# Reordering the last two blocks and rewriting the 64-token mixer of a graph attention and slice attention kernel

**Profile.** How to read it: one execution, slowest core, us unless ns; L and a number is a source line. 1 busy time by engine, 2 the same in 40 slices (tenths; PEclk the granted TensorE clock), 3 DMA queues, 4 the chain that set the end, 5 groups by cost and what they waited for, 6 DMA issues and landing times.

```text
span 1034.9 us, 18877 instructions
## 1 busy us (share of the span) xinstructions
PE 945.8 (91%) x5941; PEld 724.4 (70%) x5941; DVE 739.5 (71%) x1497; ACT 681.4 (66%) x1121; POOL 205.1 (20%) x139
## 2 busy tenths in 40 slices
PE   3949999999999999999999999999999966758998
PEld 2935567777777777777777777777777633648998
DVE  2999357687787869687786969687786763563665
ACT  1537579878888888878888888878888734000221
POOL 0035002032231313032131313032131231000000
PEclk9859999999999999999999999999999968556999
DMA  9648979999999999999999999999998251321994
GB/s 269 244 163 300 350 286 400 398 374 406 386 390 405 384 407 386 410 384 405 389 387 405 383 407 386 409 385 402 391 389 315 75 183 53 117 87 41 294 291 146
DMA packets 130451, 328.05 MB, mean 317 GB/s; under 512 B 8409, under 2 KB 46681, under 8 KB 130417
## 3 DMA queue, kind: packets, MB, share of 16 engines
q1 hardware_dynamic: 102960, 301.81, 76.7%
q10 hardware_dynamic: 27456, 25.81, 7.4%
HBM read 302.44 MB, written 25.17 MB: 317 GB/s over the span
## 4 chain that ended last, share of the span: by engine, by line
PE 67%; DVE 19%; issue 7%; ACT 3%; ACTq 2%; POOL 1%; DVEq 0%; POOLq 0%
PE acc L906 36%; PE pair L906 12%; PE tp L979 8%; PE pST L906 5%; DVE r L1546 4%; PE tp L1210 3%; DVE mask L1317 2%; DVE lg L1548 2%; DVE r L1554 2%; ACT adjT L821 2%; DVE vst L1276 1%; PE tp L906 1%; PE tp L1034 1%; ACTq L693 1%; DVE xst L1270 1%
## 5 line engine op out<-in xcount | busy, mean ns | idle before, releaser
L821 ACT ACTIVATE adjT<-tp 128x1024 fp32r<-128x1024 uint8 x512 | 493.3, 1034 | 90.6 <-PE acc L906 61.5
L906 PE MATMUL acc<-adjT,ghi 128*128 128x512 f32 x1024 | 434.5, 424 | 14.4 <-ACT adjT L821 10.5
L906 PE MATMUL acc<-adjT,glo 128*128 128x512 f32 x1024 | 403.4, 394 | 0.0
L1317 DVE TENSOR_SCALAR mask<-adj 128x2048 uint8<-128x2048 int32 x256 | 338.0, 1330 | 62.0 <-PE tp L979 60.1
L906 PEld LDWEIGHTS acc<-adjT,ghi 128*128 128x128 f32 x1024 | 193.6, 189 | 77.0 <-ACT adjT L821 24.7
L906 PEld LDWEIGHTS acc<-adjT,glo 128*128 128x128 f32 x1024 | 194.3, 190 | 35.2 <-issue 3.6
L979 PEld LDWEIGHTS tp<-identb,mask 128*128 128x128 bf16 x2048 | 117.7, 99 | 75.1 <-issue 62.3
L979 PE MATMUL tp<-identb,mask 128*128 128x128 bf16 x2048 | 160.0, 222 | 2.1 <-DVE flag L1407 2.1
L615 POOL TENSOR_TENSOR sw<-es,r 128x1024 f32<-128x1024 f32 x32 | 82.2, 2569 | 198.7 <-DVE r L1555 198.7
L900 ACT ACTIVATE inw<-tp 128x512 f32<-128x512 f32 x32 | 19.1, 597 | 95.1 <-PE tp L1210 95.1
L589 POOL TENSOR_TENSOR c<-c,expo 128x8 f32<-128x8 f32 x16 | 26.2, 1638 | 269.3 <-ACT c L747 269.3
(11 more groups left out here) (303 smaller groups left out, 950.9 us busy)
## 6 DMA issues: line engine op xcount, KB each, us to landing
adj<-in_adj_dram SPq DMA_DIRECT2D x128, 2048.0 KB, 11.2
slice_weights_scratch<-sw ACTq DMA_DIRECT2D x16, 1024.0 KB, 12.3
swl<-slice_weights_scratch SPq DMA_DIRECT2D x8, 1024.0 KB, 5.9
inT<-slice_weights_scratch SPq DMA_DIRECT2D x8, 1024.0 KB, 6.0
xs<-in_x_dram SPq DMA_DIRECT2D x16, 256.0 KB, 10.8
xin<-in_x_dram ACTq DMA_DIRECT2D x16, 256.0 KB, 14.7
x_scratch<-x ACTq DMA_DIRECT2D x16, 256.0 KB, 10.1
out_dram<-lg SPq DMA_DIRECT2D x16, 256.0 KB, 3.6
```

The source lines that it names most:

```text
L821: act.activation(adjT[:, n % NAT, :], tp8[m % NTP][:, n % GPM, :], ACT.Copy, bias=-FLOOR)\
L906: return pe.matmul(out_ap, lhsT, rhs, start=start, stop=stop)
L1317: ts(mask[:, h % NMB, :, :], adjb[q % NBUF].rearrange("p (a h j) -> p a h j", a=TA, h=MPQ)[:, :, h % MPQ, :], 0, FLOOR, ALU.is_gt, ALU.add ...
```

**Starting point.**

| | before |
|---|---|
| time, median of 3 runs | 1033.96 us (1031.89 to 1034.19) |
| the profiled execution | 1036.61 us, span 1034.9 us |
| PE busy | 945.8 us (91%) |
| DVE busy | 739.5 us (71%) |
| ACT busy | 681.4 us (66%) |
| POOL busy | 205.1 us (20%) |
| mean granted TensorE clock | 0.937 |

**Reference program.**

```python
x = x + gnn(layernorm(x), adj)            # x 8192 x 128, adj 8192 x 8192 int32, about 8 edges a row
x = x + ffn(layernorm(x))
# gnn: h from a hyperbolic map of x; att = softmax(where(adj > 0, e, -9e15)); h' = att @ h; elu, maps, sigmoid
# ffn: 8 heads of 64
sw  = softmax((xm @ W_slice.T + b_slice) / temp)          # slice weights, 8192 x 8 x 64
st  = einsum('bhnc,bhng->bhgc', fx, sw) / (sw.sum(2) + 1e-5)   # 64 slice tokens of 512
ot  = hydra(st)                                           # the mixer, on 64 tokens
out = einsum('bhgc,bhng->bhnc', ot, sw) @ out_w.T + out_b
# hydra(u):
z, xBC, dt = split(u @ in_w.T)                            # 512, 640, 2 x 8 (forward and backward)
dt  = softplus(dt + dt_bias); xBC = silu(conv3(xBC) + conv_b); x, B, C = split(xBC)
y   = shifted forward scan + shifted backward scan        # h = h*exp(-dt*exp(A_log)) + dt*B*x; y = C.h
y   = (y + x * repeat(x @ fcD_w.T + Dp, 64)) * silu(z)
out = y * rsqrt(mean(y*y) + 1e-5) * norm_w @ out_w.T
```

**Patch.** The two loops of empty groups become straight lists on every engine, in an order by need. The loads of the mixer's weights wait until the masks have left the adjacency buffers that they go into, no longer for the last product. Some tiles of the last block have buffers of their own (`x1n_late`, `lg_late`, `es_late`, `r8_late`, `late_pair`). In the mixer silu becomes half times (1 + tanh), the third tap and the bias of the convolution go to ScalarE, the forward and the backward direction share one tile of 128 partitions, the product for dt comes first and that for z after the scan's inputs, the D term is computed once per head and spread by a small product, norm_w is folded into the output weights as they are turned, and the output product runs on the values before the root mean square scale, which is applied behind it. The small masks and zeros are made by GpSimd in `prepare_mixer`, ahead of the last roots. The products on 64 tokens that need 16 matmuls go through a helper `tall`. The diff, cut:

```diff
-CHAIN_B = 7
-
-(F_UT, F_SILU, F_DTEXP, F_AD, F_ZEXP, F_XA, F_SEG, F_M, F_YQ, F_YN, F_OT, F_MO) = range(1, 13)
+CHAIN_B = 5
+
+(F_UT, F_DT, F_BC, F_SBC, F_AD, F_CB, F_XB, F_SX, F_XS, F_FC, F_M, F_YQ, F_OT, F_MO) = range(1, 15)
+(P_SN, P_U, P_DT, P_BC, P_X, P_SEG, P_CB, P_XT, P_FC, P_Z, P_FE, P_Y, P_MS, P_OUT, P_MO) = range(1, 16)
+(A_AE, A_DT, A_BL, A_BT, A_XL, A_XT, A_SEG, A_Z) = range(1, 9)
 NFB = 4
-NFW = 18
+NFW = 15
...
+        def turned_rows(e):
+
+            return acc[:, :] if isinstance(e, int) and e == NSB - 1 else pL[:, :]
+
+        def normed(e):
+
+            return x1n_late if isinstance(e, int) and e == NSB - 1 else x1n
+
+        def softmax_buffers(e, a):
+
+            last = isinstance(e, int) and e == NSB - 1 and a == 1
+            return (lg_late, es_late, r8_late) if last else (lg, es, r8)
+
+        def logit_banks(e, a):
+
+            late = isinstance(e, int) and (e == NSB - 2 or e == NSB - 1 and a == 1)
+            return late_pair if late else pair[:, :]
...
-                sp.wait_ge(s_mask, NM * NSB)
-                sp.wait_ge(s_mm, NG * NSB)
+                sp.wait_ge(s_mask, NM * NSB - (NQ - 6) * MPQ)
...
-                    sp.wait_ge(s_fp, 5)
+                    sp.wait_ge(s_fp, P_Z)
...
+                pool.tensor_scalar(cw[:, 0:KC, :], cw[:, 0:KC, :], 0.5, None, ALU.mult).then_inc(s_fg, 1)
+                pool.tensor_scalar(cw[0:NS, KC:6, :], cw[0:NS, KC:6, :], 0.5, None, ALU.mult).then_inc(s_fg, 1)
+                pool.tensor_scalar(cb[:, 0:KC], cb[:, 0:KC], 0.5, None, ALU.mult).then_inc(s_fg, 1)
+                pool.tensor_scalar(cb[0:NS, KC:6], cb[0:NS, KC:6], 0.5, None, ALU.mult).then_inc(s_fg, 1)
+                pool.memset(xb[:, :, 0:2], 0.0).then_inc(s_fg, 1)
...
+                d, e = NSB - 2, NSB - 1
+                deviation(d)
+                keep_factor(d)
+                norm_roots(e)
+                pool.memset(x1n_late[:, :, 0], 1.0).then_inc(s_x1c, 1)
+                prepare_mixer()
+                sigmoid_roots(e)
+                slice_weights(d, 0)
+                deviation(e)
+                keep_factor(e)
+                slice_weights(d, 1)
+                slice_weights(e, 0)
+                slice_weights(e, 1)
...
-                for n in range(NG):
-                    second(NSB - 2, n)
-                    first(NSB - 1, n)
-                store_sw(NSB - 2)
-                for n in range(NG):
-                    second(NSB - 1, n)
-                    for k in turned_at(n):
-                        copy_turned(k)
-                store_sw(NSB - 1)
+                d, e = NSB - 2, NSB - 1
+                turned_next = iter(range(len(TURNED)))
+
+                def copies(k):
+
+                    for _ in range(k):
+                        copy_turned(next(turned_next))
+                copy_acc(e, False)
+                store_x1(d)
+                load_x(e)
+                copy_x1nH(d)
+                exp_means(e)
+                copies(2)
+                square_elu(e)
+                exp_logits(d, 0)
+                copies(4)
+                sigmoid(e)
+                copies(1)
+                exp_logits(d, 1)
+                exp_norm(e)
+                copies(len(TURNED) - 7)
+                store_x1(e)
+                store_sw(d)
+                copy_x1nH(e)
+                exp_logits(e, 0)
+                exp_logits(e, 1)
+                store_sw(e)
...
-            act.activation(Ae[0:G, :], Ae[0:G, :], ACT.Exp).then_inc(s_fa, 1)
-            fa(F_SILU, xg[:, 0:KC, :], xa[:, 0:KC, :], ACT.Exp, scale=-1.0)
-            act.activation(xg[0:NS, KC:6, :], xa[0:NS, KC:6, :], ACT.Exp, scale=-1.0).then_inc(s_fa, 1)
-            fa(F_DTEXP, dts[0:G, 2, :], dts[0:G, 1, :], ACT.Exp)
-            fa(F_ZEXP, sgz, zT, ACT.Exp, scale=-1.0)
-            fa(F_SEG, EF[0:G, :], EF[0:G, :], ACT.Exp)
-            act.activation(EB[0:G, :], EB[0:G, :], ACT.Exp).then_inc(s_fa, 1)
+            act.activation(Ae[:, :], Ae[:, :], ACT.Exp).then_inc(s_fa, 1)
+            act.wait_ge(s_fd, F_DT)
+            act.activation(dts[:, 2, :], dts[:, 1, :], ACT.Exp).then_inc(s_fa, 1)
+
+            def last_tap(p, chunks):
+
+                for c in chunks:
+                    last = act.activation(xa[0:p, c, :], xb[0:p, c, 2:], ACT.Identity,
+                                          scale=cw[0:p, c, 2:3], bias=cb[0:p, c:c + 1])
+                last.then_inc(s_fa, 1)
+            act.wait_ge(s_fd, F_BC)
+            act.wait_ge(s_fg, 17)
+            last_tap(NS, range(KC, 6))
+            act.wait_ge(s_fd, F_SBC)
+            act.activation(xg[0:NS, KC:6, :], xa[0:NS, KC:6, :], ACT.Tanh).then_inc(s_fa, 1)
+            act.wait_ge(s_fd, F_XB)
+            last_tap(P, range(KC))
+            act.wait_ge(s_fd, F_SX)
+            act.activation(xg[:, 0:KC, :], xa[:, 0:KC, :], ACT.Tanh).then_inc(s_fa, 1)
+            act.wait_ge(s_fp, P_SEG)
+            act.activation(E2, tpf[2], ACT.Exp).then_inc(s_fa, 1)
+            act.wait_ge(s_fp, P_Z)
+            act.activation(sgz, tpf[3][:, 0:KC * G].rearrange("p (c g) -> p c g", g=G), ACT.Tanh, scale=0.5)\
+                .then_inc(s_fa, 1)
...
-                for n in range(NG):
-                    second(NSB - 2, n, NSB)
-                    first(NSB - 1, n)
-                for n in range(NG):
-                    second(NSB - 1, n, NSB)
-                    for k in turned_at(n):
-                        turn(k)
+                d, e = NSB - 2, NSB - 1
+                turned_next = iter(range(len(TURNED)))
+
+                def turns(k):
+
+                    for _ in range(k):
+                        turn(next(turned_next))
+                aggregate(e)
+                turn_x1n(d)
+                turns(2)
+                logits(d, 0, e)
+                turns(2)
+                logits(d, 1, e)
+                turns(10)
+                slices(d, 0)
+                slices(d, 1)
+                turns(len(TURNED) - 14)
+                turn_x1n(e)
+                slices(d, 2)
+                slices(d, 3)
+                logits(e, 0, NSB)
+                logits(e, 1, NSB)
+                for a in range(TA):
+                    slices(e, a)
...
-            mm(pST[:, :], zeros[:, :], WcH[:, :].bitcast(F32), start=False, stop=True).then_inc(s_st, 1)
+                mm(pST[:, :], zeros[:, :], WcH[:, :].bitcast(F32), start=False, stop=True).then_inc(s_st, 1)
+
+
+            def tall(bank, weights, rhs):
+
+                for c in range(KC):
+                    for k in range(KC):
+                        last = mm(bank[:, c * G:(c + 1) * G], weights(k, c), rhs[:, k, :], k == 0, k == KC - 1)
+                return last
 
             pe.wait_ge(s_ftc, len(TURNED))
             pe.wait_ge(s_std, 1)
             pe.wait_ge(s_fr, 2)
-            mm(pW[:, :], first_row[:, :], STacc[:, :]).then_inc(s_fp, 1)
+            half_rows = lambda h: slice(h % 2 * 64, h % 2 * 64 + 64)
+            half_cols = lambda h: slice(h // 2 * G, (h // 2 + 1) * G)
             for h in range(H):
-                r = (h % 2) * 64
-                last = mm(pL[r:r + 64, (h // 2) * G:(h // 2 + 1) * G], wfT[:, h * HD:(h + 1) * HD],
-                          STacc[:, h * G:(h + 1) * G])
+                last = mm(pW[half_rows(h), half_cols(h)], first_row[:, 0:HD], STacc[:, h * G:(h + 1) * G])
             last.then_inc(s_fp, 1)
+            for h in range(H):
+                last = mm(pL[half_rows(h), half_cols(h)], wfT[:, h * HD:(h + 1) * HD], STacc[:, h * G:(h + 1) * G])
+            last.then_inc(s_fp, 1)
 
             pe.wait_ge(s_fd, F_UT)
-            for c in range(KC):
+            for i in range(2):
+                a = DIP - 2 * H + i * H
                 for k in range(KC):
-                    last = mm(pST[:, c * G:(c + 1) * G], inT[:, k, DI + c * P:DI + (c + 1) * P], uT[:, k, :],
-                              k == 0, k == KC - 1)
+                    last = mm(pW[i * G:(i + 1) * G, 256:256 + H], uT[:, k, :], inT[:, k, a:a + H], k == 0, k == KC - 1)
+            last.then_inc(s_fp, 1)
             for c in range(2):
                 a = 2 * DI + c * NS
                 for k in range(KC):
                     last = mm(acc[0:NS, c * G:(c + 1) * G], inT[:, k, a:a + NS], uT[:, k, :], k == 0, k == KC - 1)
             last.then_inc(s_fp, 1)
-            for k in range(KC):
-                last = mm(tpf[0][0:G, 0:2 * H], uT[:, k, :], inT[:, k, DIP - 2 * H:DIP], k == 0, k == KC - 1)
+            tall(pST, lambda k, c: inT[:, k, DI + c * P:DI + (c + 1) * P], uT).then_inc(s_fp, 1)
+
+            pe.wait_ge(s_fd, F_AD)
+            pe.wait_ge(s_fg, 17)
+            mm(tpf[2], Mbd[:, :], a2[:, :]).then_inc(s_fp, 1)
+            pe.wait_ge(s_fd, F_CB)
+            for i in range(2):
+                last = mm(pW[i * G:(i + 1) * G, 264:264 + G], xa[0:NS, KC, :], Csh[0:NS, i * G:(i + 1) * G])
             last.then_inc(s_fp, 1)
-            for c in range(KC):
-                for k in range(KC):
```

(254 more changed lines are left out.)

173 lines of the change are left out of this document (92 added, 81 removed).

**After the run.** Run time went down by 2.2%.

The changed kernel takes 1010.25 us (median of 4 runs, 1009.62 to 1010.42) against 1033.85 us before (1031.89 to 1034.19): ratio 0.9776, 95% interval 0.9762 to 0.9789. That is 23.6 us less. The profiled executions took 1036.61 and 1009.62 us, with spans of 1034.9 and 1007.9 us, so the traces have 27.0 us to account for.

What follows compares the result with a forecast made beforehand. The prediction held that one chain, with no engine full, sets the end from the adjacency's last product to the mixer's result. It summed 1034 - 8 (tail) - 17 (mixer) = 1009 us, range 1000 to 1018.

Steps and rivals of the forecast that it cites:

- Mixer, forecast 17 us: Mixer, some 64 us before the change: 21 us of operations removed, 4 us added back, net 17 us less.
- 21 us of removed operations: Mixer: two silu reciprocals with adds, half the tap operations, the logarithm, doubled direction operations and root chain go, some 21 us.
- 4 us back: Mixer: placing dt and B, C ahead of x adds 4 us to the chain.
- three products of 16 matmuls stay on the chain: Mixer: xBC, fcD and out, 7.1 us each at half clock; fcD shrinks but z takes its place.
- Tail, forecast 8 us: Tail of the last two blocks, some 56 us before: the new order ends its slice sums 8 us earlier.
- the slice sums would end 8 us earlier: Tail: earlier turned rows and a second softmax free of waiting end the slice sums 8 us earlier (6 to 11).
- the rows of block 15 turned near 848 us: Tail: rows turned near 848 instead of 854.3 us, though most weight transposes still stand ahead of them.
- the second pair's softmax no longer waiting for the first pair's buffers: Tail: this freed softmax, with the earlier turned rows, ends the slice sums 8 us earlier.
- The weights are there in time: Tail: in the new order the mixer's weights have arrived when needed; no separate size given.
- The last stage, forecast untouched: Last stage of 90 us: hardly touched; two loads now wait for z, but 16 us should lie between.
- The feared way to a loss: Turned weights and GpSimd's preparation delay block 15 beyond the mixer's saving, or last-stage loads are late: 1040 us; slower 0.03.
- The clock of the mixer, forecast to stay at 0.50: Mixer: clock left at 0.50, since a product of 16 matmuls costs 7.1 us even where the engine is full.

**Why the prediction was right, and where it was not.**

The forecast was 1009 us (1000 to 1018) from 1034 us; the kernel took 1010.25 us. The way and the size held, and the mixer held for the reasons given; the tail's size held in part by luck. Term by term, with the mixer as the main cause:

**The main cause.** The mixer of 64 tokens shrank from 64.3 to 45.5 us, 18.8 of the 27.0 us by which the two profiled executions differ, and 12.9 us of that lie in one stretch: from the copy of the x product to the transposes of x, VectorE and ScalarE had 16.4 us of small dependent operations before, and 3.45 us after. With the new mixer and the old order of the tail the kernel took 1015.94 us; with the whole change 1010.25 us. Before the change this stretch held the taps (4.9 us), the softplus logarithm (3.7 us) and the silus with their reciprocals (4.1 us) in a row; now the logarithm runs under the 7.03 us of the x product, two taps remain on VectorE, and silu is one operation behind a tanh. TensorE was busy for 11.4 of those 16.4 us before, with products that the chain did not have to wait for; one of them, for z, could move behind the stretch at no cost because the product of the D term, as long as itself (7.03 us), had gone from there. Over the mixer TensorE's idle time fell from 19.9 to 6.5 us and its busy time from 44.4 to 38.9 us.

**What the parts are worth.** With the dt order, the tanh silus and the scale behind the output product undone together the kernel took 1021.35 us and the mixer 57.1 us, 11.7 us more. Alone, the mixer's stage grew by 4.4 us with dt behind x, by 3.2 us with the scale ahead of the output product, and by 1.8 us with the exponential silus: 9.4 us. The clock accounts for the missing 2.3 us, and no interaction is needed: in these kernels the first products behind the scaled tokens ran in part at a granted clock of 1.00 and were up to 1.7 us faster than in the full change (the x product 5.35 us with dt behind it, 6.29 us with all three undone, 7.03 us in the full change). With these differences added back, an estimate from the same traces, the three cost about 6.1, 3.9 and 3.3 us, 13.3 us in all, and together about 12.4 us. The other 7.1 us of the mixer weren't isolated. Comparing the kernel before with the one that has the three undone, 2.2 us lie in the first steps (two copies gone, narrower first products, and a clock of 1.00 instead of 0.50), 4.0 us between the end of the products and the transposes of x (taps and merged directions), 0.8 us are the x product's clock, and 0.1 us lie elsewhere.

**Mixer, forecast 17 us, measured 18.8 us.** The forecast took 21 us of removed operations, a sum that it did not itemize, and gave 4 us back for placing dt and B and C ahead of x. Measured, it is 19.7 and 0.9 us; both terms were too high, and the misses in part cancel. The 4 us was too much: before the change the kernel waited for B and C (1.91 us) behind x anyway, so only the dt product was added, and the scaled tokens to the copy of x grew from 9.1 to 10.0 us, 0.9 us. The forecast that three products of 16 matmuls stay on the chain, as z takes the place of the D term's, is borne out: 7.03, 7.02 and, within the 8.81 us piece, the output product. From the transposes of x to the end of the head products it is 14.9 us after and 15.1 us before. There 5.1 us of VectorE work left the chain, and z, the spreading of the heads and doubled transposes filled the gap.

**Tail, forecast 8 us, measured 7.1 us, but by another road.** The forecast's step was that the slice sums would end 8 us earlier (6 to 11), with the rows of block 15 turned near 848 us instead of 854.3 and the second pair's softmax no longer waiting for the first pair's buffers. Counted from the tail's start, the slice sums ended 4.1 us earlier (49.65 us behind it against 53.7 us), outside that range. Three stretches make the 7.1 us.

First, 3.5 us up to the logits. The rows were turned at 851.77 us after a tail start that is itself 2.3 us earlier, so 31.9 us behind it, against 32.1 us before: nothing was won up to there. TensorE still had the transposes of weights ahead of them, though the rows had been ready since 849.64 us. But ScalarE's copies of weights no longer stand among the steps from these rows to the logits, which begin 34.4 us after the tail's start instead of 37.9 us.

Second, 0.5 us from the logits to the end of the slice sums (15.3 us against 15.8 us). The second pair's softmax in its own buffers does run beside the first pair's, and the last slice weights were ready 11.9 us behind the logits' start instead of 13.8 us. In the kernel before, the second pair's maximum began only behind the first pair's sum. But what TensorE then still had to do took 3.4 us instead of 2.0 us: the first pair's sums had begun at a granted clock of 0.50 (864 to 867 us) and were not done. The rows of the kernel before, logits, second maximum and last slice weights:

```profile
860.09 1.60 PE pair L906 x6
...
866.75 1.17 DVE r L1546
...
871.96 1.90 POOL sw L615
```

Third, 3.1 us from the end of the slice sums to the mixer's first product (1.1 us against 4.2 us). Before, TensorE stood for 2.24 us, waiting for nothing that the profile shows, ahead of a product with zeros of 1.12 us that closes the bank `pST`; after, the last slice sum closes it. The forecast has no such term. Without it the tail would have gained about 4 us, half of the forecast, so that the size came out is luck.

With the new mixer and the old order and buffers in the tail, but early loads, two banks for the transposes and no closing product, the tail was 57.9 us and the kernel 5.7 us slower than the full change. From the last slice sums to the mixer it was 0.8 us there, which bears out the third stretch; the other two weren't isolated.

**The condition that the forecast took for granted.** "The weights are there in time" was right, their loads began at 795.50 us instead of 824.98. It carries more than the forecast said: with the same new order and the loads at their old place the kernel took 1026.41 us and the tail 67.3 us, since the first transposes of weights stand ahead of block 14's logits and TensorE waited 16.42 us for them. With early loads and the old order the tail was 57.9 us, which is no shorter than before.

**The last stage, forecast untouched, measured 1.2 us longer.** Its loads weren't late, as the two that wait for z began at 899.53 us, 16.6 us ahead of it; its first block's products ran longer at half clock. After the last products of the mixer TensorE's granted clock came back to 1.00 at about 947.6 us before, 3.3 us into this stage, and at about 921.9 us after, 5.8 us into it. The first transposes and the first products took 3.67 and 4.54 us after, against 3.42 and 3.57 us before, which is the 1.2 us. From the windows of the kernel after (us, busy of PE, PEld, DVE, ACT and POOL, granted clock, DMA share, GB/s):

```profile
920.00:921.00 1.00, 1.00 (x7) 1.00 (x6) 0.94 (x2) 0.00 (x0) 0.00 (x0) 0.50 0.00 0
...
922.00:923.00 1.00, 1.00 (x11) 1.00 (x11) 0.18 (x1) 0.00 (x0) 0.00 (x0) 1.00 0.00 0
```

**The feared way to a loss.** GpSimd's new preparation ahead of the last roots took 6 us (830.0 to 836.0) and was done just in time: the roots waited on until 837.15 us for ScalarE. So it cost nothing, with 1.1 us to spare.

**The clock of the mixer, forecast to stay at 0.50, was 1.00 for the first 3.5 us and 0.50 from then on.** Before it was 0.50 from the first product on. The eight products that take 1.12 us before took 0.67 us after, so the clock gave some tenths of a microsecond, which the forecast didn't have. The products of 16 matmuls all ran at 0.50 in both kernels, 7.0 to 7.1 us each, and none of the main gain is in them.

**What to carry to other kernels.**

In a short stage of dependent steps, look for the stretch in which the chain runs through a row of small operations, even if the fullest engine has other work beside it, and start the branch with the longest such row first, under a product that is needed anyway. A scale per column can be applied behind a product instead of ahead of it, so that its chain runs beside the product. An order by need holds only if the data of what comes first is there: here the same order lost 16 us when its loads came late. When parts are undone one at a time, compare the same product across the traces too: here the clock at the stage's start differed, and hid up to 1.7 us of a part's price.
